# Three token segments of 6, 6 and 5 tiles instead of two of 9 and 8, the first ranked and scattered inside the front

## The chip, the cores and the metric

The kernel runs on one core of a Trainium2 chip. The metric is the device time of one execution, in microseconds (us). The engines have these names in the profile: PE is the matmul engine (PEld its weight loads), DVE the vector engine, ACT the scalar engine, POOL the general engine that issues the indexed DMAs here, SP the engine that issues most plain DMAs. Each runs its own queue of instructions in order and meets the others through semaphores.

## The reference

A small vision transformer block on 128 images: a patch embedding gives 17 tokens of 192 values per image, then comes a linear attention, then a sparse pair of expert layers.

```python
emb = jnp.einsum('bpd,ed->bpe', patches, W) + b + pos
h = concatenate([cls_tok, emb])
h = h + attn(layernorm(h))          # elu+1 linear attention, 12 heads
x = layernorm(h)
w_fk = topk_softmax(x @ W_fk + b_fk, emb_fk)   # 4 of 128 neurons
w_rk = topk_softmax(x @ W_rk + b_rk, emb_rk)   # 4 of 128 neurons
hh  = einsum('bsnr,bsn->bsr', einsum('bsd,ndr->bsnr', x, f_know), w_fk)
out = einsum('bsnd,bsn->bsd', einsum('bsr,nrd->bsnd', hh, r_know), w_rk)
return h + out
```

There are 128 x 17 = 2176 tokens, all in float32. Only 4 of the 128 neurons of each layer count for a token, so the kernel sorts the token copies by neuron and multiplies each neuron's matrix with its own tokens only.

## The kernel before

**The front** runs 19 tiles of 7 images (119 tokens) through a software pipeline. In step `i` each engine works on the embedding of tile `i`, the attention of tiles `i-1` to `i-3`, the logits of tile `i-4` and the top-4 selection of tile `i-5`; so there are 24 steps, 0 to 23, the last ones with less and less in them. The steps 6 to 17 are a hardware loop. On DVE a step begins with the attention result (line 897), the maxima (905) and the second layer norm (911, signal `x2_ready`); on PE it holds the attention scores (521), the transpose of that norm (529, waits for `x2_ready`), the projection (545), and the logits (587) near its end.

**Tokens in tiles of 128.** `TILES` is 17. The selected neurons of all tokens are written to memory and come back as masks `M[t]` and running sums `MPRE[t]`. `rank(t)` (PE, lines 480 to 485, six matmuls) counts for each token its place among the tokens of its neuron, `slots(t)` (DVE, lines 876 to 890) turns that into row numbers `IDX`, and `spread_x(t)` (POOL, line 1157) scatters the 128 tokens with four indexed DMAs, one for each of the four neurons, into the sorted tensor `xs`.

**Segments.** `CUTS` splits the tiles in segments, each with its own `xs`, `ys`, `zs`. Within a segment each of the 128 neurons has a fixed block of 32 rows, and what does not fit goes to spare blocks. A chunk is 512 rows, so 8 chunks are fixed in every segment, and `SPARES` more are added for the worst case: `(K*n-K)//32*32` rows for `n` tokens. Segments of 9 and 8 tiles have 8+9 and 8+8 chunks, 33 in all. `count(s)`, `blocks(s)` and `slack(s)` work out the blocks before the ranks of a segment can be read; `ETAB` holds the spare blocks' neurons.

**Experts.** Stages FEAT[s] (x to h) and REST[s] (h to out) run as FEAT0, FEAT1, REST0, REST1. A chunk is two units; a unit is 128 x 2 rows, transposed on PE (633), copied by ACT (769), multiplied on PE (655), copied out by ACT (777). SP loads and stores chunks (415, 420). Spare chunks need their neurons' matrices copied into place (`WS`, line 344), by DVE in `beside(...)` and by ACT in turn. FEAT[s] starts when all scatters of its segment have landed (`x_sent[s]`). The upper half of `f_know` overwrites the front's memory; SP issues its two DMAs (409, `f_in_upper`) once the front's last tile has been selected (`z_done`, `idx_kept`, `negmax`), just ahead of the first row loads in its queue. `r_know` is loaded after the last FEAT stage.

**POOL after FEAT** gathers each token's four rows (1161), DVE combines them (1096 to 1102), POOL scatters the result for REST (1157): `gather(t)` goes two tiles ahead of `spread_h(t)`. At the end it gathers the four results per token again and DVE adds them (1120).

## Time before, and how the profile is read

| | us |
|---|---|
| time before, median of 3 runs | 623.89 (623.32 to 624.05) |
| the profiled execution, its own time | 625.64 |
| its span, first to last instruction | 623.4 |
| mean granted PE clock | 0.829 of full |

Times in the rows count from the span's start. A row of the timeline is: start, duration, engine, line, operation, what is written and read, how many merged, and in brackets how long the engine sat idle before it and what ended that. In a row of the windows view the granted clock of PE, the DMA share and GB/s stand last. The windows shown run from a stage's first matmul to its last. A slice of the page is 15.6 us.

### The profile page before, as it was taken

To read this page: it belongs to the slowest core of one execution; us is meant where nothing else is said; L and a number is where in the kernel's file an instruction comes from. 1 tells how busy PE (TensorE), PEld (TensorE's weight loads), DVE (VectorE), ACT (ScalarE), POOL (GpSimd) and SP (SyncE) were. 2 spreads that over 40 slices of the span, in tenths; PEclk is the share of its full clock that TensorE was granted. 3 is DMA by queue.
4 is the path that set the end of the run, shared out by engine and by line. 5 is a ranking of instruction groups with operands and counts; after the bars stand their busy time and mean duration, and the time that the engine had idled before them with its cause. 6 is when DMAs were issued, how large, how long until landed. Compare 5 with 4: busy or idle time off the path is not lost.

```text
span 623.4 us, 16487 instructions
## 1 busy us (share of the span) xinstructions
PE 425.2 (68%) x5550; PEld 309.9 (50%) x5550; DVE 334.4 (54%) x1257; ACT 250.8 (40%) x743; POOL 360.1 (58%) x578
## 2 busy tenths in 40 slices
PE   2899999999999848268995899300577528774000
PEld 2778888888887524156674667200234204332000
DVE  2558788888888769737331844100523225661332
ACT  0334443544445210037773676300488615753000
POOL 1225354554644587777304777776777777741773
PEclk9899999999999555579998899855699958897555
DMA  8112558676673359978765678699788637884332
GB/s 220 48 37 62 175 162 255 213 245 209 233 244 105 96 150 216 274 246 244 218 195 178 180 246 242 184 428 422 246 262 273 201 109 223 288 275 143 91 98 57
DMA packets 60727, 124.56 MB, mean 200 GB/s; under 512 B 13351, under 2 KB 31317, under 8 KB 59957
## 3 DMA queue, kind: packets, MB, share of 16 engines
q1 hardware_dynamic: 46325, 88.43, 45.2%
q0 software_dynamic: 10880, 22.30, 12.0%
q10 hardware_dynamic: 3456, 12.98, 6.0%
q8 instruction: 37, 0.61, 0.4%
q14 instruction: 29, 0.24, 0.1%
HBM read 71.74 MB, written 51.94 MB: 198 GB/s over the span
## 4 chain that ended last, share of the span: by engine, by line
POOL 27%; PE 13%; issue 11%; DMA 8%; ACT 4%; DVE 3%; ACTq 1%; POOLq 0%; DVEq 0%; SPq 0%
POOL G L1161 15%; POOL xs L1157 12%; PE PB L655 8%; PE PB L633 4%; DMA zs<-ROOM 2%; DMA G<-ys,IDX 2%; DMA xs<-X,IDX 1%; ACT XBT L769 1%; ACT ROOM L344 1%; ACT ROOM L777 1%; ACTq L331 1%; ACT W L344 1%; DMA H<-xs 1%; DMA ROOM<-xs 0%; DMA G<-zs,IDX 0%
## 5 line engine op out<-in xcount | busy, mean ns | idle before, releaser
L655 PE MATMUL PB<-W,XBT 96*32 96x128 f32 (+1 forms) x2080 | 100.5, 325 | 29.2 <-ACT XBT L769 20.0
L1161 POOL DMA_INDIRECT G<-ys,IDX x68 | 66.0, 970 | 51.7 <-DMA ys<-H 31.3
L1161 POOL DMA_INDIRECT G<-zs,IDX x68 | 65.4, 962 | 38.7 <-issue 38.4
L655 PEld LDWEIGHTS PB<-W,XBT 96*32 96x32 f32 (+1 forms) x2080 | 56.1, 115 | 58.9 <-ACT XBT L769 29.9
L1157 POOL DMA_INDIRECT xs<-HSTG,IDX x68 | 67.1, 986 | 22.8 <-issue 20.4
L1157 POOL DMA_INDIRECT xs<-X,IDX x68 | 67.6, 995 | 21.7 <-issue 19.5
L769 ACT COPY XBT<-PB 96x512 f32<-96x512 f32 (+1 forms) x132 | 63.1, 478 | 32.7 <-PE PB L633 30.3
L633 PE MATMUL PB<-CST,ROOM 128*128 128x128 f32 x132 | 31.5, 328 | 59.5 <-issue 46.6
L1143 POOL TENSOR_TENSOR W<-W 119x1 f32<-119x1 f32 x38 | 8.6, 227 | 98.6 <-DVE W L946 82.7
L1120 DVE SCALAR_TENSOR_TENSOR H<-G,WT,H 128x192 f32<-128x192 f32 x68 | 28.5, 419 | 60.7 <-DMA G<-zs,IDX 58.9
L633 PE MATMUL PB<-CST,H 128*96 128x128 f32 x264 | 44.3, 295 | 21.2 <-DMA H<-xs 21.2
L633 PEld LDWEIGHTS PB<-CST,ROOM 128*128 128x128 f32 x132 | 14.7, 154 | 82.0 <-issue 63.8
L344 DVE COPY ROOM<-W 96x256 f32 x140 | 33.0, 301 | 41.1 <-PE PB L655 32.4
L1096 DVE TENSOR_SCALAR HSTG<-G,WT 128x128 f32<-128x128 f32 x17 | 5.2, 309 | 89.9 <-DMA G<-ys,IDX 89.9
L344 ACT COPY W<-W 128x192 f32 x112 | 31.0, 351 | 50.0 <-DMA W<-rknow 43.5
L513 PE MATMUL PB<-W 128*119 128x192 f32 x228 | 44.5, 350 | 7.2 <-DMA W<-xt 7.2
L777 ACT COPY ROOM<-PB 128x384 f32<-128x384 f32 x66 | 31.7, 480 | 32.6 <-PE PB L655 25.6
L633 PEld LDWEIGHTS PB<-CST,H 128*96 128x96 f32 x264 | 27.5, 132 | 34.7 <-issue 28.5
L513 PEld LDWEIGHTS PB<-W 128*119 128x119 f32 x228 | 40.2, 198 | 7.1 <-DMA W<-bias 7.1
L344 DVE COPY W<-W 128x192 f32 x160 | 33.5, 280 | 15.2 <-issue 7.9
L950 DVE TENSOR_TENSOR W<-PB,CST 119x476 f32<-119x476 f32 x57 | 36.6, 643 | 0.4 <-PE PB L521 0.4
L777 ACT COPY H<-PB 128x256 f32<-128x256 f32 x66 | 24.5, 371 | 29.4 <-PE PB L655 23.0
(164 smaller groups left out, 889.0 us busy)
## 6 DMA issues: line engine op xcount, KB each, us to landing
H<-xs SPq DMA_DIRECT2D x33, 384.0 KB
zs<-ROOM SPq DMA_DIRECT2D x33, 384.0 KB
W<-rknow SPq DMA_DIRECT2D x4, 3072.0 KB, 25.5
ys<-H SPq DMA_DIRECT2D x33, 256.0 KB
ROOM<-xs SPq DMA_DIRECT2D x33, 256.0 KB
W<-xt SPq DMA_DIRECT2D x19, 357.0 KB, 4.3
xs<-G ACTq DMA_DIRECT2D x12, 544.0 KB, 3.9
W<-fknow SPq DMA_DIRECT2D x16, 384.0 KB, 6.0
```

Source lines behind the costliest of these rows:

```text
L331: return nc.values_load_multi_w_load_instructions(ETAB[0:1, st.rest + 2 * st.seg, 4 * k:4 * k + 8], engines=[kind], min_val=0, max_val=(NN ...
L344: last = copy(st.WS[k % len(st.WS)][:, b * st.wcol:(b + 1) * st.wcol], W[0:st.m, ds(starts[b], st.wcol)])
L513: last = mm(PE_E, XT[:, j, k], WT[:, k], start=(k == 0), stop=(k == KC - 1))
L633: last = tr(PB[g % 2][0:st.m, t * 128:(t + 1) * 128], st.XB[:, c % NX, at:at + st.m], ID)
L655: last = mm(PB[2 + (n + 1) % 4][b * BS:(b + 1) * BS, g * st.n:(g + 1) * st.n], XBT[0:st.m, n % 2, col:col + BS], w[:, at:at + st.n], start ...
L769: nc.scalar.copy(XBT[0:st.m, n % 2, 0:width], PB[n % 2][0:st.m, 0:width]).then_inc(S["rows_T_evac"], 1)
L777: nc.scalar.copy(st.YB[:, g % 2, u % 2 * 2 * st.n:(u % 2 + 1) * 2 * st.n], PB[2 + (n + 1) % 4][:, 0:2 * st.n]).then_inc(S["mm_evac"], 1)
L950: V.tensor_tensor(SM[:, r].rearrange("p c e t -> p (c e) t"), PE_S[r].rearrange("p c e t -> p (c e) t"), IMASK.rearrange("p (o t) -> p o t ...
L1120: last = V.scalar_tensor_tensor(H[:, t], G[:, j, k], WT128[:, t, 1, k:k + 1], H[:, t], ALU.mult, ALU.add)
L1143: GP.tensor_tensor(c(0), MV[:, m, 1:2], LNC[:, 1:2], ALU.add).then_inc(S[s], 1)
L1157: pool.indirect_dma_start(out=dst, out_offset=bass.IndirectOffsetOnAxis(ap=IDX[:, t, q, k:k + 1], axis=0), in_=src, in_offset=None).then_i ...
L1161: pool.indirect_dma_start(out=G[:, t % 3, k, 0:cols], out_offset=None, in_=src, in_offset=bass.IndirectOffsetOnAxis(ap=IDX[:, t, q, k:k + ...
```

## The change

`CUTS` becomes (0, 6, 12, 17). The segments then have 8+6, 8+6 and 8+5 chunks, 41 in all, and there are three FEAT and three REST stages. `FIRST` is 17: `rank(i-17)` stands at the end of PE's step `i` for `i` from 17 to 23, `slots(i-17)` at the end of DVE's step `i`, so that seven tiles (0 to 6) are ranked in the front; before, there were four, with `rank(0)` at the head of step 20, `rank(1)` to `rank(3)` at the ends of steps 20 to 22, and `slots(i-20)` on DVE one step behind. POOL scatters tile 0 in two halves in steps 17 and 18, and one tile in each of steps 19 to 23. `blocks(0)` moves from step 18 to 15. Ranks 10 to 16 are issued between the units of FEAT0, one after each third unit. The weight homes of FEAT0 shrink from 5 to 4 sets; FEAT0's order begins with four fixed chunks. The weight copies of DVE are distributed anew over combine() and finish(). POOL no longer drains its two-tile lead at a segment's end.

```diff
-CUTS = (0, 9, TILES)
+CUTS = (0, 6, 12, TILES)
-ORDERS[0] = [0, 1] + [c for c in ORDERS[0] if c > 1]
+HALF = FIXED // 2
+ORDERS[0] = list(range(HALF)) + [c for p in zip(range(FIXED, FIXED + HALF), range(HALF, FIXED)) for c in p] + list(range(FIXED + HALF, CHUNKS[0]))
-EARLY = 4
+EARLY = CUTS[1] + 1
+FIRST = NT - 2
-ZPARTS = 12
+ZPARTS = 8
...
+        def ranked(t):
+            return 2 if t < 3 else 3 + t % 3 if t < EARLY else 6 + t % 2
...
+                    if isinstance(i, int) and i > FIRST:
+                        pe.wait_ge(S["rank_read"], i - FIRST)
...
-                if isinstance(i, int) and NT < i < NT + EARLY:
-                    if i == NT + 1:
+                if isinstance(i, int) and i >= FIRST:
+                    pe.wait_ge(S["act_qk"], min(i, NT))
+                    if i == FIRST + 3:
                         pe.wait_ge(S["s_masked"], 3 * NT)
-                    rank(i - NT)
+                    rank(i - FIRST)
...
-                    if st is FEAT[0] and u < 4:
-                        pe.wait_ge(S["rank_read"], TILES - 3 + u)
-                    if st is FEAT[0] and u == 4:
+                    if st is FEAT[0] and u == 2 * HALF:
                         pe.wait_ge(S["f_in_upper"], 32)
...
+                    if st is FEAT[0] and u % 3 == 2 and EARLY + 3 + u // 3 < TILES:
+                        rank(EARLY + 3 + u // 3)
...
-                if isinstance(i, int) and i > NT:
-                    if i == NT + 1:
-                        dve.wait_ge(S["slack0_kept"], 1)
-                    slots(i - NT - 1)
+                if isinstance(i, int) and i >= FIRST:
+                    dve.wait_ge(S["slack_kept"], seg(i - FIRST) + 1)
+                    slots(i - FIRST)
...
-                if i == NT + 1:
+                if i == FIRST:
                     pool.wait_ge(S["zeroed"], 16 * ZPARTS * NS)
-                    pool.wait_ge(S["x2_in0"], 16 * CUTS[1])
-                if i > NT:
-                    spread_x(i - NT - 1)
+                    pool.wait_ge(S["x2_in0"], 16 * LOADED)
+                    spread_x(0, range(0, K // 2))
+                elif i == FIRST + 1:
+                    spread_x(0, range(K // 2, K))
+                elif i > FIRST + 1:
+                    spread_x(i - FIRST - 1)
```

The DVE queue where step 18 turns into step 19, before: the attention scaling, then the next step's first operations, down to the second norm that PE waits for. RA, SV and IDX belong to `slots`.

```order
L990 TENSOR_TENSOR W<-W 96x238 [waits den_done,ks_ready]
L897 TENSOR_TENSOR W<-PB,W 96x238 [waits proj_done,o_done,rd_kept]
L905 MAX W<-W 119x8 [waits consts_in,log_evac]
L905 MAX W<-W 119x8
L911 TENSOR_SCALAR W<-H,W 119x192 [waits x2T_done,x2_out0,rstd2]
```

The same turn after the change, at the end of step 19 into step 20 (the lines are 13 further down).

```order
L1003 TENSOR_TENSOR W<-W 96x238 [waits den_done,ks_ready]
L889 SCALAR_TENSOR_TENSOR RA<-PB,G 128x256 [waits slots_sorted,rank_done,slack_kept]
L891 TENSOR_TENSOR RA<-PB,RA 128x256 [waits raised]
L894 MAX SV<-RA 128x8 [waits rank_read]
L894 MAX SV<-RA 128x8
L898 CAST KEY<-SV 128x8 [waits idx_ready,slots_sorted]
L900 TENSOR_SCALAR KLO<-KEY 128x8 [waits key_ready]
L901 TENSOR_SCALAR KHI<-KEY 128x8
L903 SCALAR_TENSOR_TENSOR IDX<-KLO,KHI 128x8 [waits key_split]
L910 TENSOR_TENSOR W<-PB,W 96x238 [waits proj_done,o_done,rd_kept]
```

Eight instructions of `slots`, the first of which waits for the rank at the end of PE's same step, now stand between one step's attention work and the next step's norm.

PE where step 17 turns into step 18, after the change: the logits, the six matmuls of `rank(0)`, and the next step's first transpose.

```order
L591 MATMUL PB<-W 119x256 [waits mid_evac]
L487 MATMUL PB<-ROOM,UB 128x256 [waits act_qk]
L488 MATMUL PB<-ROOM,ONES 128x256
L489 MATMUL PB<-ROOM,UB 128x256
L490 MATMUL PB<-ROOM,LIFT 128x256
L491 MATMUL PB<-ROOM,ONES 128x256
L492 MATMUL PB<-TAGS,ONES 128x256
L508 MATMUL PB<-CST,W 96x119 [waits s_masked,y_ready]
```

Before, the logits there were followed by two pairs of small matmuls of `count(0)` and then by the transpose. The rank is new in steps 17 to 19.

## Rows read from the trace of the kernel before

**Rows 1.** The page: DVE's busy tenths, PE's clock (40 slices); the chain.

```profile
DVE  2558788888888769737331844100523225661332
...
PEclk9899999999999555579998899855699958897555
...
POOL 27%; PE 13%; issue 11%; DMA 8%; ACT 4%; DVE 3%; ACTq 1%; POOLq 0%; DVEq 0%; SPq 0%
```

**Rows 2.** Windows FEAT0, FEAT1, REST0, REST1: length, busy PE, PEld, DVE, ACT, POOL.

```profile
270.00:330.60 60.60, 56.08 (x1224) 42.20 (x1224) 28.08 (x111) 40.31 (x99) 25.30 (x25) 0.97 0.72 218
335.30:396.30 61.00, 54.42 (x1152) 40.73 (x1152) 30.93 (x116) 40.54 (x103) 46.66 (x48) 0.94 0.69 210
442.90:504.00 61.10, 44.42 (x612) 21.85 (x612) 24.14 (x101) 41.21 (x132) 46.52 (x48) 0.89 0.69 222
514.30:569.40 55.10, 44.48 (x576) 21.80 (x576) 31.83 (x116) 33.87 (x104) 31.66 (x33) 0.86 0.72 235
```

**Rows 3.** Timeline of PE, the expert stages: starts, and the waits inside.

```profile
270.04 1.91 PE L633 MATMUL PB<-CST,H 128*96 128x128 f32 x8 [16.40 <-DMA H<-xs]
...
274.40 1.08 PE L655 MATMUL PB<-W,XBT 96*32 96x128 f32 x32
...
275.98 1.08 PE L655 MATMUL PB<-W,XBT 96*32 96x128 f32 x32
...
499.57 2.32 PE L655 MATMUL PB<-W,XBT 128*32 128x192 f32 x24 [6.37 <-DVE W L344]
...
514.33 1.11 PE L633 MATMUL PB<-CST,ROOM 128*128 128x128 f32 x4 [10.57 <-DMA ROOM<-xs]
```

**Rows 4.** Timeline of POOL: segment 0's last scatter, first gathers, last gather.

```profile
259.60 0.97 POOL L1157 DMA_INDIRECT xs<-X,IDX  x1 [0.30 <-issue]
...
333.86 0.98 POOL L1161 DMA_INDIRECT G<-ys,IDX  x1 [31.25 <-DMA ys<-H]
...
574.01 0.94 POOL L1161 DMA_INDIRECT G<-zs,IDX  x1 [18.30 <-issue]
...
613.36 0.95 POOL L1161 DMA_INDIRECT G<-zs,IDX  x1 [0.31 <-issue]
```

**Rows 5.** Timeline of SP: the upper half of f_know, FEAT0's first row loads.

```profile
229.52 0.81 SPq L409 DMA_DIRECT2D W<-fknow  x2
266.33 1.31 SPq L415 DMA_DIRECT2D H<-xs  x3
```

**Rows 6.** From issue to landing: line 409 (f_know, 2 DMAs), line 444 (r_know, 4 DMAs).

```profile
DMA to landing us min/median/max: 18.5/24.9/31.3
...
DMA to landing us min/median/max: 16.0/25.5/36.8
```

**Rows 7.** Timeline of PE in the front's steps 18 to 22.

```profile
184.68 0.41 PE L529 MATMUL PB<-CST,W 119*96 119x119 f32 x2
...
193.76 0.41 PE L529 MATMUL PB<-CST,W 119*96 119x119 f32 x2
...
200.29 0.27 PE L480 MATMUL PB<-ROOM,UB 128*128 128x256 bf16 x1
...
201.05 1.08 PE L521 MATMUL PB<-W 32*119 32x238 f32 x12
...
205.44 0.96 PE L565 MATMUL PB<-W 96*128 96x119 f32 x4 [1.79 <-DVE W L970]
...
212.18 0.63 PE L529 MATMUL PB<-CST,W 119*96 119x119 f32 x2
...
218.73 0.63 PE L529 MATMUL PB<-CST,W 119*96 119x119 f32 x2 [0.75 <-DVE W L911]
```

**Rows 8.** Timeline of DVE: one slots(), and the last tile's selection.

```profile
220.24 0.42 DVE L876 SCALAR_TENSOR_TENSOR RA<-PB,G 128x256 f32<-128x256 f32 x1
...
222.18 0.22 DVE L890 SCALAR_TENSOR_TENSOR IDX<-KLO,KHI 128x8 int32<-128x8 int32 x1
...
225.19 0.15 DVE L941 CAST W<-W 119x8 f32<-119x8 uint32 x1
```

More of the change, by code:

```diff
@@ L605, in _ @@
             pe.wait_ge(S["rd_kept"], NT)
+            pe.wait_ge(S["slack_kept"], 2)
+            count(2)
+            pe.wait_ge(S["log_evac"], NT)
             rank(EARLY)
[L607 to L622 removed]
+            pe.wait_ge(S["nb_ready"], 1)
+            pe.wait_ge(S["rank_read"], EARLY)
+            mm(PB[5][:, 0:2 * NS], UIB[:], NB[:], start=True, stop=True).then_inc(S["base_done"], 1)
+            pe.wait_ge(S["nbr_ready"], 3)
+            slack(2)
+            rank(EARLY + 1)
+            pe.wait_ge(S["ge_ready"], 1)
+            for p in range(2 * NS):
+                last = mm(FIRSTS[p], UB[:, NN - 1:NN], GE[:, p], start=True, stop=True)
+            last.then_inc(S["etab_done"], 1)
+            rank(EARLY + 2)
             def experts(st):
@@ L782, in weights @@
                     if p < st.sets // 2 and st.by_act(2 * p):
+                        if st is FEAT[0] and half == 0:
+                            act.wait_ge(S["etab_ready"], 1)
+                            act.wait_ge(S["slots_sorted"], EARLY + 1)
+                            act.wait_ge(S["sorted_ready"], 1)
+                            act.wait_ge(S["f_in"], 16 * PARTS)
+                            act.wait_ge(S["f_in_upper"], 32)
+                            act.wait_ge(x_sent[0], 16 * K * CUTS[1])
                         if half == 0:
@@ L799, in experts @@
                     weights(pair(u) + AHEAD, 0)
-            act.wait_ge(S["slots_sorted"], TILES)
-            act.wait_ge(S["f_in"], 16 * PARTS)
-            act.wait_ge(S["f_in_upper"], 32)
             for st in FEAT + REST:
-                if st.rest and st.seg == 0:
+                if st is REST[0]:
                     act.wait_ge(S["r_in"], 64)
-                else:
+                elif st is not FEAT[0]:
                     act.wait_ge(x_sent[st.seg], 16 * K * (CUTS[st.seg + 1] - CUTS[st.seg]))
+                    act.wait_ge(S["slots_sorted"], TILES)
                 experts(st)
@@ L1022, in _ @@
             last.then_inc(S["ge_ready"], 1)
-            for t in range(EARLY + 2, CUTS[1]):
-                slots(t)
-            dve.wait_ge(S["slack1_kept"], 1)
-            for t in range(CUTS[1], TILES):
-                slots(t)
             def beside(st, done, steps):
@@ L1039, in _ @@
             V.reciprocal(ZS[:], ZS[:]).then_inc(S["z_inverted"], 1)
-            dve.wait_ge(S["etab_ready"], 1)
-            dve.wait_ge(S["f_in"], 16 * PARTS)
-            dve.wait_ge(S["f_in_upper"], 32)
-            dve.wait_ge(x_sent[0], 16 * K * CUTS[1])
-            beside(FEAT[0], 0, 4)
+            slots(EARLY + 1)
             dve.wait_ge(S["exped"], 1)
@@ L1079, in _ @@
             dve.wait_ge(S["sorted_ready"], 1)
-            for part in range(1, 4):
-                beside(FEAT[0], part, 4)
+            slots(EARLY + 2)
+            late = TILES - EARLY - 3
+            for part in range(late):
+                if EARLY + 3 + part == CUTS[2]:
+                    dve.wait_ge(S["slack_kept"], 3)
+                slots(EARLY + 3 + part)
+                if part == 0:
+                    dve.wait_ge(S["etab_ready"], 1)
+                    dve.wait_ge(S["f_in"], 16 * PARTS)
+                    dve.wait_ge(S["f_in_upper"], 32)
+                    dve.wait_ge(x_sent[0], 16 * K * CUTS[1])
+                beside(FEAT[0], part, late)
             def combine(t):
@@ L1126, in _ @@
             for t in range(TILES):
-                if t < CUTS[1]:
-                    beside(REST[1], t, CUTS[1])
+                if t < 4:
+                    beside(REST[1], t, 4)
+                elif t < 10:
+                    beside(REST[2], t - 4, 6)
                 finish(t)
@@ L1153, in rstd, with scatter @@
                 GP.tensor_tensor(c(5), c(3), c(1), ALU.mult).then_inc(S["rstd" + s[4]], 1)
-            def scatter(dst, t, q, src, signal):
-                for k in range(K):
+            def scatter(dst, t, q, src, signal, places=range(K)):
+                for k in places:
                     pool.indirect_dma_start(out=dst, out_offset=bass.IndirectOffsetOnAxis(ap=IDX[:, t, q, k:k + 1], axis=0), in_=src, in_offset=None).then_inc(signal, 16)
@@ L1209, in _ @@
             pool.wait_ge(S["sorted_ready"], 1)
-            for s in range(NS):
-                FEAT[s].all_stored(pool)
-                for t in range(CUTS[s], CUTS[s + 1] + 2):
-                    if t < CUTS[s + 1]:
-                        if t >= 3:
-                            pool.wait_ge(S["h_ready"], t - 2)
-                        gather(t, 0, ys_d[s], R, S[f"y_in{t % 3}"])
-                    if t >= CUTS[s] + 2:
-                        spread_h(t - 2)
+            for t in range(TILES):
+                if t in CUTS:
+                    FEAT[seg(t)].all_stored(pool)
+                if t >= 3:
+                    pool.wait_ge(S["h_ready"], t - 2)
+                gather(t, 0, ys_d[seg(t)], R, S[f"y_in{t % 3}"])
+                if t >= 2:
+                    spread_h(t - 2)
+            spread_h(TILES - 2)
+            spread_h(TILES - 1)
             for t in range(TILES):
```

151 lines of the change are left out of this document (70 added, 81 removed).

## The prediction

> **What bounds the kernel now.** I read the page's chain first: POOL has 27% of it and PE 13% [rows 1]. Then the windows of the four expert stages: each takes 55 to 61 us, PE is busy for 44 to 56 of them, at nearly the full clock [rows 2]. Their edges give the gaps: FEAT1 begins 4.7 us after FEAT0's last matmul, REST0 46.6 us after FEAT1's, while `r_know` is loaded [rows 2]. Last the timelines of PE and POOL, for what starts each stage. FEAT0 begins at 270.0, when its rows have landed; REST1 at 514.3, after a wait of 10.6 us for rows that POOL's scatters release, and a wait of 6.4 us for a weight copy stands near REST0's end [rows 3]. So PE's stages lie end to end, and POOL holds them up only between REST0 and REST1. In front of them stands the scatter of segment 0, whose last DMA is issued at 259.6; behind them the gather of the last segment, 32 DMAs from 574.0 to 613.4, and 10.0 us more to the span's end at 623.4 [rows 4]. I count the path through PE: start of FEAT0, FEAT stages, load, REST stages, tail.
>
> **FEAT stages.** 33 chunks are 66 units; 41 chunks are 82. FEAT0 took 60.6 us for 34 units, which is 1.78 a unit with its starts and small waits; FEAT1 61.0 for 32, which is 1.91 with a 3 us wait for a weight copy behind combine(0). That copy is now made ahead of combine(0), so I take 1.78 for all: 82 x 1.78 = 146.0. The seven late ranks are six matmuls each; at full clock six last 0.76 (from 200.29 to 201.05) [rows 7]: 5.3 us. Two stage boundaries of 4.7 instead of one: 9.4. Together 160.7. Before it was 396.3 - 270.0 = 126.3. **+34.4.** The floor is the undisturbed unit, 1.58 from one unit's matmuls to the next one's [rows 3]: 129.6 + 5.3 + 9.4 and 2 for the starts, 146.3, **+20**. The late ranks' readers on DVE stand before weight copies that wait for PE; going through the units I find each rank's predecessor read at least two units before PE asks, so I add no wait. If one did wait, it would cost about the 3 us seen in FEAT1, and a slow stretch behind it.
>
> **The load of r_know** is not touched: 46.6.
>
> **REST stages.** REST0 took 61.1 for 34 units, 52.5 without the 6.4 us wait and the 2 us around it: 1.55 a unit. REST1 took 1.72. I take the middle, 1.64: 82 x 1.64 = 134.5, and two boundaries of 5: 144.5. Before it was 569.4 - 442.9 = 126.5, with some 19 us of waiting for POOL in it. **+18.0.** That POOL no longer holds PE up follows from its own sum: from the first gather on it needs 17 tiles of 8 DMAs at 1.27 = 173 us before the last h is scattered, while REST2, which needs it, starts 160 + 47 + 90 us after FEAT0 does. There is a wait of about 10 us for combine(12), because DVE now waits for `r_know` ahead of it; it lies in that slack. I take 1.5 a unit, just under REST0's, as the floor: 133, **+6.5**.
>
> **The tail.** The last segment has 5 tiles, 20 gathers instead of 32. At (613.36 - 574.01) / 31 = 1.27 each [rows 4]: **-15.2.** The gathers of the earlier segments lie beside REST.
>
> **The start of FEAT0.** Two things gate it. One is the scatter: 24 DMAs instead of 36, and begun three steps earlier. The other is SP's queue. The two DMAs of `f_in_upper`, issued at 229.5, took 18.5 and 31.3 us, so they landed at 248.0 and 261.2; the rows were requested at 266.3, after them [rows 5, 6]. `r_know`'s four equal DMAs of the same queue, issued together, landed 16.0 to 36.8 us later, one after the other [rows 6]: the queue serves one transfer and then the next. So row loads that are requested earlier stand behind `f_in_upper`, and FEAT0 starts when that has landed, plus about 2 us. By the Trainium skill, page DMA: Bandwidth & Descriptors, section Queues, rings and completion order, descriptors on each DMA engine are consumed in ring order; the staggered landings agree with that.
>
> `f_in_upper` is issued when the front's last tile has been selected, on DVE at 225.3 [rows 8] and copied by POOL behind it. So the front's own length decides. DVE is over 8 tenths busy in the steady steps [rows 1]; a slots() takes 2.2 us from its first to its last start, 2.4 with the end [rows 8]. In steps 17 to 19 it is new, and it waits for a rank that ends 0.8 us after the logits. PE's transpose at line 529 waits for the norm behind it. Step by step, for that transpose: in step 18 it moves from 184.7 to 187.0 (slots 182.1 to 184.5, then 2.4 us of DVE work; `blocks(0)`, 0.9, is gone). In step 19 from 193.8 to 198.0, with a gap of 2.4 us on PE. A gap of 1.8 us at 205.4 was followed by half clock [rows 7], and the slices from 203 to 265 show it [rows 1]; I count 2.5 us for that here. In step 20 slots(2) ends at 210.7, and the transpose moves to 211.8, +9.8. From here slots and rank are in one step, so the chain norm, transpose, logits, rank (1.3 at half clock), slots, norm is closed: 10.5 us for step 21 with its `blocks(1)`, 9.5 for step 22, where transposes at 212.2 and 218.7 show 6.5 now [rows 7]. They move to 227 and 236. The last tile is selected at 247 instead of 225.3, `f_in_upper` is issued at 247.4 (before, POOL's scatters held it to 229.5), and lands at 279. FEAT0 starts at 281 instead of 270.0: **+11**. Bounds: if DVE's idle time takes up all but three slots (7.3 - 4.5, with two more us of ranks), the delay is 5, landing 266, start 268: -2. If row loads overtook `f_in_upper` as well, the gate would be the scatter: its last DMA with a delay of 5 at 239, landing 6.7 later, 3.7 for the load: 250, -20.
>
> **The sum.** 11 + 34.4 + 0 + 18.0 - 15.2 = +48.2 us. On the profiled execution: span 623.4 + 48.2 = 671.6, its own time 625.6 + 48.2 = 673.8. The median of the runs is 1.75 us below the profiled one, so I predict 672.1.
>
> **Rivals.**
> - *The front is hardly delayed.* DVE hides most slots, FEAT0 starts at 268. For it: DVE has nearly 2 tenths idle in each step [rows 1]. Against: slots waits for a rank at the end of the same step. 672.1 - 13 = 659. Chance 0.17.
> - *Row loads are not behind f_in_upper.* Then with the delayed front segment 0 is scattered at 258.5 and PE starts at 262, with some 3 us wait for `f_in_upper` at unit 8: 672.1 - 16 = 656. Against it: the staggered landings. Chance 0.14.
> - *The stages run at their floor and start early: faster.* 20 + 6.5 - 15.2 = +11.3 with no change at the start. It is faster only if FEAT0 starts over 11 us earlier, before 258.7; at 250 it gives 623.9 - 8.7 = 615. For it: the undisturbed units in FEAT0. Against: the queue and the front both speak for a start after 258. Chance 0.07.
> - *The late ranks stall FEAT0.* If each of seven waits 3 us for DVE and loses the clock for a while (5 us each), it is +35: 707. For it: DVE's copies wait for PE and PE's rank for DVE. Chance 0.10.
> - *No change* within 0.2%, about what a measurement of this kernel can tell: 0.01, a chance meeting of the terms.
>
> That leaves 0.51 for the forecast, within 665 to 690. The range that should hold the time 8 times in 10 reaches from 645 to 690: it holds the first two rivals, and leaves out the floor and the stalls. Slower 0.92, same 0.01, faster 0.07.
>
> **What the changed profile would show.** FEAT0's first transpose on PE near 281, with a DMA landing ahead of it; `f_in_upper` issued near 247; line 529's counterpart in the last steps spaced by 9.5 to 10.5 us, each waiting for DVE; half clock from step 19; three FEAT stages of about 55, 50 and 46 us; REST stages of 46, 46 and 43 us with gaps of 5; no PE wait for POOL's scatters; the last 20 gathers behind the last store. Wrong would make it: rows that land before `f_in_upper`; a front that keeps its pace; units well under 1.6 us; a POOL that is still late for a REST stage.

## The result, and the profile after

The changed kernel takes 675.0 us (median of 4 runs, 670.7 to 680.2); the kernel before took 623.7 beside it. The ratio is 1.084, with a 95% interval of 1.079 to 1.089. The prediction was 672.1, within 645 to 690. The profiled execution took 673.57, its span is 671.8. An execution can fall into a slower state of the chip: three of the four executions of experiment 1, its profiled one among them, and two of the four of experiment 4 did, so these two totals stand without a ratio and nothing is worked out from them.

The page of the changed kernel answers to [rows 1] (DVE's busy tenths and PE's granted clock in 40 slices of 16.8 us, then the chain by engine and by line):

```profile
DVE  2568767788787548216654505410023326066122
...
PEclk9999989999998555569988997996559979979955
...
PE 24%; DMA 16%; ACT 9%; issue 6%; POOL 5%; ACTq 2%; SPq 2%; DVE 1%; POOLq 0%; DVEq 0%
PE PB L661 16%; PE PB L641 7%; DMA W<-rknow 5%; DMA xs<-X,IDX 4%; DMA H<-xs 3%; DMA zs<-ROOM 3%; POOL G L1177 3%; ACT W L351 2%; ACT XBT L777 2%; ACT ROOM L351 2%; POOL xs L1173 2%; ACT ROOM L785 1%; ACTq L338 1%; ACT H L785 1%; DMA ROOM<-xs 1%
```

POOL had 27% of the chain (the work that ended last, followed back) and has 5%; PE went from 13% to 24%, and transfers stand in second place. The six expert stages, in windows as in [rows 2] (start:end, length, then busy time of PE, PEld, DVE, ACT and POOL, granted clock, share of the DMA engines, GB/s):

```profile
291.07:347.70 56.63, 53.34 (x1050) 38.84 (x1050) 28.43 (x120) 34.82 (x87) 27.58 (x28) 0.95 0.72 207
352.41:403.20 50.79, 47.24 (x1008) 35.54 (x1008) 17.83 (x68) 34.50 (x87) 38.09 (x39) 0.94 0.70 215
407.82:454.60 46.78, 43.54 (x936) 32.79 (x936) 15.55 (x58) 30.56 (x75) 35.59 (x37) 0.95 0.69 215
499.67:543.60 43.93, 35.38 (x504) 17.95 (x504) 15.35 (x64) 31.25 (x100) 27.29 (x28) 0.94 0.71 234
548.46:589.60 41.14, 34.69 (x504) 18.12 (x504) 13.00 (x48) 30.43 (x95) 22.11 (x23) 0.95 0.75 250
593.83:632.90 39.07, 33.17 (x468) 17.16 (x468) 21.16 (x74) 24.63 (x74) 22.37 (x24) 0.92 0.77 251
```

From these edges the whole difference can be booked, term by term of the prediction:

| term | before | after | difference | predicted |
|---|---|---|---|---|
| FEAT0's first transpose | 270.0 | 291.1 | +21.1 | +11 |
| FEAT stages with boundaries | 126.3 | 163.5 | +37.2 | +34.4 |
| gap with `r_know` | 46.6 | 45.1 | -1.5 | 0 |
| REST stages with boundaries | 126.5 | 133.2 | +6.7 | +18.0 |
| REST's end to the span's end | 54.0 | 38.9 | -15.1 | -15.2 |
| sum | 623.4 | 671.8 | +48.4 | +48.2 |

The sum is right to a fraction of a microsecond, and two of its terms are not: one is 10 too small, the other 11 too large. FEAT is 2.8 above its term.

**The start.** PE's attention matmuls in the front's loop show that something before the late ranks had already cost time (timeline of PE: start, length, line, what the idle time ahead of it ended with; the first and a later one):

```profile
75.29 1.18 PE L523 MATMUL PB<-W 32*119 32x238 f32 x12 [0.93 <-issue]
...
152.19 1.08 PE L523 MATMUL PB<-W 32*119 32x238 f32 x12 [0.58 <-issue]
```

Before, the same line starts at 75.31 and at 144.24. The seven steps between take 68.9 us there and 76.9 here: most of them 10.5 to 10.8 instead of 9.85, and one 13.0 (from 86.13 to 99.08). The waits of ACT between 60 and 160 us (us in total, times, longest) name where: 16.4 us, up to 2.4 at a time, at the copy of line 709, with nothing in the profile that it waited for; the kernel before shows 9.4 in nine times there, none over 1.7.

```profile
ACT W L709 <- issue: 16.4, 8, 2.4
```

Ahead of that copy stand the DMAs that zero the sorted tensors, which ACT issues at the end of each step: one step of the changed kernel, then one of the kernel before.

```profile
117.92 1.82 ACTq L753 DMA_DIRECT2D xs<-G  x3
...
93.23 0.84 ACTq L743 DMA_DIRECT2D xs<-G  x2
```

Then come the five transposes of line 529 that [rows 7] stand for, which the prediction had worked out one by one:

```profile
195.19 0.38 PE L529 MATMUL PB<-CST,W 119*96 119x119 f32 x2 [1.03 <-DVE H L937]
206.31 0.41 PE L529 MATMUL PB<-CST,W 119*96 119x119 f32 x2 [1.79 <-DVE W L924]
219.37 0.64 PE L529 MATMUL PB<-CST,W 119*96 119x119 f32 x2 [3.04 <-DVE W L924]
234.85 0.63 PE L529 MATMUL PB<-CST,W 119*96 119x119 f32 x2 [3.84 <-DVE W L924]
243.63 0.63 PE L529 MATMUL PB<-CST,W 119*96 119x119 f32 x2 [2.99 <-DVE W L924]
```

Predicted were 187.0, 198.0, 211.8, 227 and 236. Each comes 7.6 to 8.3 us later, about the 8 us that the loop had lost. Last the gate of FEAT0, on SP, in the chain (start, length, step) and on PE, which answers to [rows 4, 5, 6]:

```profile
256.50 0.85 SPq L416 DMA_DIRECT2D W<-fknow  x2
```

```profile
DMA to landing us min/median/max: 18.0/24.6/31.3
```

```profile
259.20 24.82 DMA xs<-X,IDX
284.10 6.83 DMA H<-xs
```

```profile
291.07 1.91 PE L641 MATMUL PB<-CST,H 128*96 128x128 f32 x8 [25.55 <-DMA H<-xs]
```

The last scatter of segment 0 took 24.82 us from its issue to its landing. Before, the same step took 6.65. It now lies beside the 6 MB of `f_in_upper`, issued 2.7 us ahead of it. The second DMA of the 6 MB, issued at 256.9, landed 31.3 us later, at 288.2; the rows, requested at 284.1, landed at 290.9.

### The profile page after: what moved, and what is told of

Read it like the earlier page. It is cut to its first block, busy times and chain, and to the rows that moved or that the text cites. A ratio compares the mean times of both kernels' runs of the same rounds, so it can differ in the third digit from the quotient of the medians.

```text
span 671.8 us, 18374 instructions
## 1 busy us (share of the span) xinstructions
PE 468.0 (70%) x6424; PEld 343.7 (51%) x6424; DVE 327.2 (49%) x1241; ACT 283.9 (42%) x834; POOL 360.8 (54%) x578
## 3 DMA queue, kind: packets, MB, share of 16 engines
q1 hardware_dynamic: 50933, 98.89, 46.6%
## 4 chain that ended last, share of the span: by engine, by line
PE 24%; DMA 16%; ACT 9%; issue 6%; POOL 5%; ACTq 2%; SPq 2%; DVE 1%; POOLq 0%; DVEq 0%
PE PB L661 16%; PE PB L641 7%; DMA W<-rknow 5%; DMA xs<-X,IDX 4%; DMA H<-xs 3%; DMA zs<-ROOM 3%; POOL G L1177 3%; ACT W L351 2%; ACT XBT L777 2%; ACT ROOM L351 2%; POOL xs L1173 2%; ACT ROOM L785 1%; ACTq L338 1%; ACT H L785 1%; DMA ROOM<-xs 1%
## 5 line engine op out<-in xcount | busy, mean ns | idle before, releaser
L661 PE MATMUL PB<-W,XBT 96*32 96x128 f32 (+1 forms) x2848 | 129.1, 315 | 27.0 <-ACT XBT L777 26.1
L661 PEld LDWEIGHTS PB<-W,XBT 96*32 96x32 f32 (+1 forms) x2848 | 77.0, 114 | 61.8 <-ACT XBT L777 39.1
L777 ACT COPY XBT<-PB 96x512 f32<-96x512 f32 (+1 forms) x164 | 78.4, 479 | 57.1 <-PE PB L641 54.5
L641 PE MATMUL PB<-CST,H 128*96 128x128 f32 x328 | 55.9, 298 | 35.4 <-DMA H<-xs 35.4
L641 PE MATMUL PB<-CST,ROOM 128*128 128x128 f32 x164 | 37.6, 317 | 54.3 <-issue 45.1
L351 DVE COPY W<-W 128x192 f32 x152 | 30.7, 273 | 76.9 <-PE PB L661 45.2
L641 PEld LDWEIGHTS PB<-CST,H 128*96 128x96 f32 x328 | 34.7, 133 | 51.6 <-issue 39.8
L785 ACT COPY ROOM<-PB 128x384 f32<-128x384 f32 x82 | 39.3, 481 | 31.9 <-PE PB L661 20.0
L785 ACT COPY H<-PB 128x256 f32<-128x256 f32 x82 | 30.4, 371 | 33.6 <-PE PB L661 31.8
L558 PE MATMUL PB<-W 96*96 96x119 f32 x304 | 37.1, 278 | 0.0
L558 PEld LDWEIGHTS PB<-W 96*96 96x96 f32 x304 | 36.3, 174 | 0.2
```

The costliest lines, as they stand in the source:

```text
L351: last = copy(st.WS[k % len(st.WS)][:, b * st.wcol:(b + 1) * st.wcol], W[0:st.m, ds(starts[b], st.wcol)])
L558: last = mm(PE_QK[:, m], WQKV[:, cc, m * HC:(m + 1) * HC], YT[:, ja, cc], start=(cc == 0), stop=(cc == 1))
L641: last = tr(PB[g % 2][0:st.m, t * 128:(t + 1) * 128], st.XB[:, c % NX, at:at + st.m], ID)
L661: last = mm(PB[2 + (n + 1) % 4][b * BS:(b + 1) * BS, g * st.n:(g + 1) * st.n], XBT[0:st.m, n % 2, col:col + BS], w[:, at:at + st.n], start ...
L777: nc.scalar.copy(XBT[0:st.m, n % 2, 0:width], PB[n % 2][0:st.m, 0:width]).then_inc(S["rows_T_evac"], 1)
L785: nc.scalar.copy(st.YB[:, g % 2, u % 2 * 2 * st.n:(u % 2 + 1) * 2 * st.n], PB[2 + (n + 1) % 4][:, 0:2 * st.n]).then_inc(S["mm_evac"], 1)
```

## The experiments

All ratios are to the kernel before on the same chip; its medians there were 622.1 to 624.1. Times inside a kernel are from its one profiled execution.

**1. The zeroing earlier.** ACT zeroed two buffers in twelve steps, two DMAs in each; now three in eight, three in each. This kernel issues the third buffer's in steps 2 to 5:

```
-                    for t, n in zip(xs_d, ROWS):
+                    for t, n in zip(xs_d[0:2], ROWS):
...
+                if isinstance(i, int) and 2 <= i < 6:
+                    act.wait_ge(S["zero_set"], 1)
+                    words = ROWS[2] * D // 128 // ZPARTS
+                    for q in (2 * i - 4, 2 * i - 3):
...
```

> The change zeroes three row buffers with 24 DMAs in eight steps of the front (three issued by ScalarE in each), where the kernel before zeroes two with 24 DMAs in twelve steps (two in each). Here segment 2's eight zero DMAs are issued in steps 2 to 5, two in each, so that steps 6 to 13 issue two again. Theory: ScalarE's third issue in each of those steps is what stretched them, from 9.9 to 10.9 us, so step 14 starts about 8 us earlier on TensorE (144 instead of 152.2 us), FEAT0 starts 8 us earlier (283 instead of 291 us) and the total is near 667 us. Rival A: steps 2 to 5 pay the same issues back there, and FEAT0 starts within 2 us of where it did; total 673 to 675. Rival B: the stretch of 8 us comes from the eight rank and slot preparations of the front and not from the zeroing; then steps 6 to 13 stay at 10.9 us.

Measured: 671.2 us (657.7 to 672.7). The loop is back at its old pace:

```profile
144.10 1.08 PE L523 MATMUL PB<-W 32*119 32x238 f32 x12
...
198.20 0.63 PE L529 MATMUL PB<-CST,W 119*96 119x119 f32 x2 [1.79 <-DVE W L930]
...
285.57 1.91 PE L641 MATMUL PB<-CST,H 128*96 128x128 f32 x8 [24.96 <-DMA H<-xs]
```

The steps take 9.85 us again, so the third DMA in each was what lengthened them: three issues took ACT 1.82 us, two take 0.84. Of the 8.0 us that the loop of the changed kernel lost, one step of 13.0 us holds 2.3 that are no part of this; in eight other kernels of the study with the same zeroing the line is at 149.8 to 155.4 at this point, seven of them at 151.4 or earlier. So the zeroing costs the loop some 5.7 us. Rivals A and B fall.

FEAT0 starts 5.5 us earlier, not 8, and that is not because of the one long step. The lead of 8.1 us still stands at the second of the last five transposes (198.20 against 206.31). It shrinks to 4.3 in the step behind it, which takes 16.85 us here and 13.07 in the changed kernel (experiment 1, then the changed kernel; the granted clock is the third number from the end):

```profile
198.20:215.05 16.85, 14.51 (x90) 11.98 (x90) 8.88 (x36) 4.39 (x14) 6.74 (x14) 0.60 0.25 73
...
206.30:219.37 13.07, 10.02 (x91) 8.64 (x91) 9.48 (x36) 4.25 (x14) 7.13 (x14) 0.82 0.33 94
```

The same work was done at a granted clock of 0.60 instead of 0.82. Experiment 4, whose front is the changed kernel's, shows the same: 149.82 in the loop, 16.5 us at 0.59 in that step, the last transpose at 243.76. Its lead of 2.4 us is gone there. So a lead from the loop is not carried whole to FEAT0, and the 5.5 us are what this edit was seen to be worth there. The total tells nothing more exact: the four executions reach from 657.7 to 672.7.

**2. The slots behind the norm.**

```
                     V.tensor_tensor(row(H, i), PE_E, BIASE[:, 0], ALU.add).then_inc(S["emb_evac"], 1)
+                if isinstance(i, int) and i > FIRST:
+                    dve.wait_ge(S["slack_kept"], seg(i - FIRST - 1) + 1)
+                    slots(i - FIRST - 1)
...
-                if isinstance(i, int) and i >= FIRST:
-                    dve.wait_ge(S["slack_kept"], seg(i - FIRST) + 1)
-                    slots(i - FIRST)
...
+            dve.wait_ge(S["slack_kept"], 2)
+            slots(EARLY - 1)
```

> The slots of segment 0's tiles (five dependent VectorE instructions and their waits for each tile) are moved within VectorE's step of the last five front steps, from its end, ahead of the next step's work, to a place behind the tensor_tensor that hands over the embedding, so that they stand behind the instruction that TensorE waits for. Theory: the front's last five steps are stretched because those slots stand ahead of the masks and norms that TensorE's transposes wait for; the interval between those transposes on TensorE falls from 12.2 us to 10 or 11, the last of them moves from 243.6 to about 235 us, and FEAT0 starts 6 to 10 us earlier; total 665 to 669 us. Rival: VectorE is simply full in these steps (its work for a step is longer than before by the slots, wherever they stand); then the last transpose stays within 2 us of 243.6, FEAT0 starts within 2 us of 291, total 673 to 675 us.

Measured: 667.7 us, ratio 1.072 (1.067 to 1.078), 7 us less than the changed kernel. The last transpose and the start of FEAT0:

```profile
235.82 0.63 PE L529 MATMUL PB<-CST,W 119*96 119x119 f32 x2 [1.42 <-DVE W L924]
...
284.27 1.91 PE L641 MATMUL PB<-CST,H 128*96 128x128 f32 x8 [27.64 <-DMA H<-xs]
```

The transpose came 7.8 us earlier than the 243.63 of the changed kernel. This front runs 2.4 us ahead before the edit acts (149.82 in the loop), which leaves 5.4 for the edit; but experiment 4's front was equally far ahead and reached its last transpose at 243.76, and against that one the edit brings 7.9. So its share lies between the two. PE's waits there fell from 3 or 4 us to about 1.5. The order inside DVE's step, not its load alone, delayed the front.

**3. The rows ahead of the 6 MB.**

```
-            for q in (2, 3):
-                sp.dma_start(W[0:HC, q * 8192:(q + 1) * 8192], ...).then_inc(S["f_in_upper"], 16)
+            sp.wait_ge(S["x2_ready"], NT)
+            sp.wait_ge(S["h_out"], 16 * NT)
+            sp.wait_ge(x_sent[0], 16 * K * CUTS[1])
...
                 for c in range(NX):
                     load(c)
+                if st is FEAT[0]:
+                    for q in (2, 3):
+                        sp.dma_start(W[0:HC, q * 8192:(q + 1) * 8192], ...).then_inc(S["f_in_upper"], 16)
```

> SyncE waits for segment 0's scatters and issues FEAT0's first three row loads ahead of the two DMAs of the knowledge table's upper half, 6 MB together, that stood ahead of them. Theory: segment 0's last scatter takes 24.8 us to land only because it shares the DMA engines with those 6 MB, and the rows land behind them for the same reason. Then this scatter lands 6 to 8 us after its issue at 259.2, the rows are requested near 266 us, FEAT0's first transpose starts near 270 us instead of 291, and the stage then waits once, in its spare chunks, for weights from the upper half (lands about 300 us): FEAT0 ends 5 to 15 us earlier than now (347.7) and the total is 660 to 670 us. Rival A: the late scatter is slow by itself (its own queue of software descriptors is backed up); it still takes over 20 us to land, and the upper half lands after that: slower, 680 to 700 us. Rival B: TensorE's wait for the upper half in the stage gives back all of it: 672 to 677 us.

Measured: 676.8 us, ratio 1.085 (1.079 to 1.092): rival B. The last scatter, issued at 259.35, had landed at 261.94, when the rows were requested, in at most 2.6 us instead of 24.8. FEAT0 began at 265.76. Its next load then stood behind the 6 MB (chain, then PE):

```profile
267.71 31.98 DMA H<-xs
```

```profile
299.73 1.09 PE L644 MATMUL PB<-CST,H 128*96 128x128 f32 x4 [20.14 <-DMA H<-xs]
```

The theory named the transfer rightly and the place of the new wait wrongly: it is not for weights from the upper half but for rows in SP's own queue, which landed at 299.7, behind the 6 MB (the second DMA landed 34.3 us after its issue at 263.8, at 298.1). The wait only changes its victim.

**4. All late ranks ahead of FEAT0.**

```
             last.then_inc(S["etab_done"], 1)
-            rank(EARLY + 2)
+            for t in range(EARLY + 2, TILES):
+                rank(t)
...
-                    if st is FEAT[0] and u % 3 == 2 and EARLY + 3 + u // 3 < TILES:
-                        rank(EARLY + 3 + u // 3)
...
```

> All seven late ranks stand on TensorE ahead of FEAT0 instead of between its units, and all their slots on VectorE ahead of the first copy of weights. Theory: the ranks cost only TensorE's own time in the stage, seven of them by 0.86 us; ahead of FEAT0 they lie in the wait for the rows, so FEAT0 takes 50 to 52 us instead of 56.7 and the total falls by about 5 us, to 669 or 670 us; GpSimd's idle time of 21 us ahead of the scatter of tile 10 goes, with no effect of its own. Rival A: the ranks between the units fill waits of TensorE in the stage, and the total stays at 674 to 676 us. Rival B: VectorE's slots ahead of the weight copies delay the first spare weights, and the stage waits for them: total over 677 us.

Measured: 675.5 us (663.9 to 679.5), too wide for a verdict. In the profile FEAT0 lasts 54.0 us instead of 56.6:

```profile
290.68:344.70 54.02, 47.75 (x1008) 35.60 (x1008) 13.29 (x61) 34.81 (x87) 20.13 (x21) 0.94 0.73 216
```

The seven ranks cost the stage 2.6 us, half of what their matmuls last; so the theory and rival A each hold by half. That the ranks do not stall the stage is shown; the total is left open.

**5. 33 chunks in three segments.** This kernel leaves out part of the work: each stage handles only its first 11 chunks instead of 14, 14 and 13, and the rows of the others are gathered as zeros. It is there to price the chunks, and is otherwise experiment 4's kernel.

```
+DONE = 11
+FULL = CHUNKS
+ORDERS = [[c for c in o if c < DONE] for o in ORDERS]
+CHUNKS = [DONE] * NS
+LEFT = [DONE - FIXED] * NS
...
```

> Leaves out part of the work: each expert stage of each pass handles only its first 11 chunks (0 to 10), 33 in a pass as in the kernel before, instead of 14, 14 and 13; the left-out chunks' rows are zeroed in the front by six more DMAs and gathered as zeros. The late ranks stand ahead of FEAT0, as in the run with the ranks before. Everything else, three segments and their boundaries too, is as changed. Theory: the chunks are what the change costs beyond the front and the boundaries: 16 units less in each pass at 1.58 (FEAT) and 1.5 (REST) is 25 and 24 us, and some waits for copied weights fewer; total 675 - 49 = 620 to 628 us, and about as much as the kernel before. Rival A: part of the stages' time is per stage, not per unit (starts, first weights, last stores); then the total falls by 35 to 40 only, to 635 to 640. Rival B: with shorter stages GpSimd's gathers and scatters hold up REST stages (they need 173 us from the first gather to the last scatter), and the total stays over 640.

Measured: 639.8 us, ratio 1.030 (1.023 to 1.038), at the edge between rival A (635 to 640) and rival B (over 640), and clear of the theory's 620 to 628. Between the profiled executions of experiment 4 and of this kernel the span falls from 671.4 to 637.1: 34.3 us, not 49. Its chain by line begins:

```profile
by line: PE PB L667 10.0%; POOL G L1188 9.5%; issue 9.0%; POOL xs L1184 6.4%; DMA W<-rknow 5.8%; PE PB L647 4.9%; DMA xs<-X,IDX 3.8%; DMA zs<-ROOM 1.7%; DMA ys<-H 1.4%; DMA ROOM<-xs 1.4%; DMA G<-zs,IDX 1.1%; DMA G<-ys,IDX 1.1%; DMA H<-xs 1.
```

POOL is back on it with 16%, as rival B has it. PE waits in the second and third stage for copies that DVE makes behind combine, 4.9 and 7.0 us in all, where experiment 4 shows no such wait, and the granted clock is down to 0.79 in the second (the window runs to the third's first matmul):

```profile
336.03:389.50 53.47, 43.69 (x792) 32.03 (x792) 16.59 (x62) 25.66 (x60) 38.01 (x41) 0.79 0.61 185
```

```profile
408.97 1.08 PE L667 MATMUL PB<-ROOM,XBT 96*32 96x128 f32 x16 [3.92 <-DVE ROOM L356]
```

From FEAT0's start to the request of FEAT2's last store it saves 10 us (440.2 - 289.2 against 451.7 - 290.7), from REST0's start to the end 23 (637.1 - 485.3 against 671.4 - 496.3). So the eight more chunks, with some 34 us, are the largest part of the change's cost. The FEAT stages gave back 10 us of the 25 expected and REST 23 of 24, so what the theory overrated is FEAT, where DVE's copies and the clock took their part.

**6 to 8. Packet size and queue of the 6 MB.** The upper half in eight DMAs with 8 KB per partition row instead of two with 32 KB (6), the two as they are on ACT's queue (7), both together (8):

```
-            for q in (2, 3):
-                sp.dma_start(W[0:HC, q * 8192:(q + 1) * 8192], f_d[:, q * 8192:(q + 1) * 8192]).then_inc(S["f_in_upper"], 16)
+            for q in range(8, 16):
+                sp.dma_start(W[0:HC, q * 2048:(q + 1) * 2048], f_d[:, q * 2048:(q + 1) * 2048]).then_inc(S["f_in_upper"], 16)
...
```

> The knowledge table's upper half (6 MB) is loaded by eight DMAs of SyncE with 8 KB in a row of each partition, instead of two with 32 KB, in the same place. Theory: a scatter's small packets take turns with the other queue's packets on each DMA engine, one for one, so their delay goes with the size of those; the last scatter of segment 0 then lands under 12 us after its issue at 259.2 (24.8 with 32 KB), and the rows are requested near 268 instead of 284.1. These rows stand behind the table on SyncE's own queue and still land near 290, so FEAT0's start and the total stay within 3 us: 672 to 677. Rival A: the engines serve the 6 MB first whatever the packets' size: the scatter still takes over 20 us. Rival B: the rows share the engines too, and FEAT0 starts 8 us or more earlier.

> The two DMAs of the table's upper half are issued by ScalarE (another queue) instead of SyncE, with 32 KB in a row as now. Theory: the last scatter still takes over 20 us to land, since its packets still take turns with those of 32 KB; the rows, requested near 284, land in about 7 us as now; total within 3 us of the changed kernel, 672 to 677. Rival: SyncE's queue is what delayed the scatter (or the rows); then FEAT0 starts over 8 us earlier and the total is under 668.

> The table's upper half is loaded by eight DMAs of ScalarE (another queue than the rows') with 8 KB in a row. Theory: both the scatter and then the row loads take turns with 8 KB packets; the scatter lands under 12 us, the rows are requested near 268 and land 3 to 8 us later, FEAT0 starts between 271 and 280 us instead of 291; at its spare chunks (unit 8, some 14 us on) it waits a few us for weights of the upper half, which lands near 290; the stage ends 5 to 12 us earlier and the total is 662 to 670 us. Rival A: ScalarE's issues (eight by about 1 us) delay what it does for the tables of the blocks and the stage gains nothing: 672 to 677. Rival B: the wait for the upper half inside the stage takes all back: the same total, but with FEAT0's first transpose near 275 and a wait of 15 us in it.

| kernel | scatter to landing | rows requested | FEAT0 | us | ratio |
|---|---|---|---|---|---|
| changed | 24.8 | 284.1 | 291.1 | 675.0 | 1.084 |
| 6: 8 KB, SP | 8.7 | 265.8 | 283.8 | 669.3 | 1.074 (1.068 to 1.080) |
| 7: 32 KB, ACT | 24.2 | 283.6 | 290.8 | 674.4 | 1.084 (1.078 to 1.090) |
| 8: 8 KB, ACT | 8.7 | 265.5 | 276.4 | 665.6 | 1.071 (1.063 to 1.078) |

The chains of 6 and 8 at that place:

```profile
257.08 8.66 DMA xs<-X,IDX
265.82 17.86 DMA H<-xs
```

```profile
256.63 8.74 DMA xs<-X,IDX
265.85 15.32 DMA H<-xs
```

The row of 8 in this chain is a later load, for a matmul at 281.2; the first rows had let PE start at 276.4:

```profile
276.37 1.92 PE L636 MATMUL PB<-CST,H 128*96 128x128 f32 x8 [13.40 <-DMA H<-xs]
```

The scatter's delay goes with the shape of the transfer beside it (fewer, longer rows: 24.8 and 24.2 us; more, shorter ones: 8.7 in both), whatever queue that is in. The length of the rows and the number of DMAs were changed together. By the Trainium skill, page DMA: Bandwidth & Descriptors, section Queues, rings and completion order, each DMA engine takes turns between its queues packet by packet. The landing times agree with that.

With short rows the engines also moved more in the same time, at the same busy share (changed kernel, then experiment 6; the last two numbers are DMA share and GB/s):

```profile
262.00:282.00 20.00, 2.45 (x13) 1.10 (x13) 10.93 (x36) 1.11 (x7) 14.51 (x15) 0.50 1.02 235
...
262.00:282.00 20.00, 1.39 (x6) 0.55 (x4) 8.84 (x26) 1.04 (x7) 12.81 (x13) 0.50 1.02 327
```

I had 6 as no gain, and it gained 6 us. Of the 7.3 us at FEAT0, 2.1 are no part of the edit: the upper half was issued at 254.4 here, not at 256.5. From that issue to FEAT0 it is 29.4 us instead of 34.6. Part of these 5.1 us is that in the changed kernel the rows, requested so late, landed 2.7 us behind the 6 MB; the rest fits the higher rate. Experiments 6 and 8 also tell a shared engine from a shared queue: rows requested at nearly the same time let PE start 18.0 us later with the 6 MB ahead of them in SP's queue, and 10.9 us later with the 6 MB in ACT's. With no such transfer it is 3.9 (experiment 11). So the place in the queue costs 7 us here, and the transfer beside them 7 more even from another queue. Kernel 8's start of FEAT0 and total lie where its theory has them; its rows took 11 us and not 3 to 8.

**9. All three repairs of the start** (1, 2 and 8).

> Three edits together: segment 2's zero DMAs in steps 2 to 5, the slots behind the instruction that TensorE waits for, and the table's upper half on ScalarE's queue with 8 KB in a row. Theory: all three act on one path, the start of FEAT0, and add up: the last of the front's transposes at 228 us (235.8 without the zeroing edit, 243.6 with none), the scatter of segment 0 done near 256, FEAT0's first transpose at 262 to 268 us and the total at 650 to 656. Rival A: with the front this short, GpSimd's scatters (1.27 us each) become what the start waits for, and the third edit gains less: FEAT0 at 270 to 276, total 658 to 664. Rival B: a shorter front loses the clock for longer: total over 664.

Measured: 654.5 us, ratio 1.051 (1.046 to 1.056), FEAT0 at 266.2. The three together gain 20.5 us on the changed kernel, and start FEAT0 24.9 us earlier. Experiments 2 and 8 alone gained 7.3 and 9.4, which leaves 3.8 for the zeroing if the gains add up, as the theory says; experiment 1 cannot check that. The kernel is still 32 us above the one before, near the 34 us of experiment 5's chunks.

**10. REST's weight copies all on DVE.**

```
-                self.share = (3, 3, 3, 2, 2, 3)[n]
+                self.share = (3, 3, 3, 99, 99, 99)[n]
```

> In the REST stages all weight copies are VectorE's; ScalarE, which now has 120 of the 272, has none, and only turns the rows and evacuates the products. Theory: a REST unit is paced by ScalarE, and takes longer where it copies weights as well; the extra chunks of the change carry no copies (272 copies of 192 columns in both kernels), which is why the mean unit fell from 1.64 to 1.49 us. Then without copies on ScalarE the three REST stages take 36 to 42 us instead of 43.9, 41.1 and 39.1, and the total falls by 4 to 9 us, to 666 to 671. Rival A: TensorE's own time (0.86 to 1.5 us of matmuls and the transposes in a unit) paces the unit whatever ScalarE does: 673 to 677. Rival B: VectorE's copies come late beside combine and finish, and TensorE waits for them: over 677.

Measured: 661.6 us, ratio 1.063 (1.057 to 1.069), 13 us less, more than the 4 to 9 expected. The three stages:

```profile
499.73:537.00 37.27, 34.28 (x504) 18.09 (x504) 24.77 (x112) 20.20 (x55) 25.30 (x26) 0.94 0.80 265
542.10:581.20 39.10, 35.50 (x504) 18.40 (x504) 21.09 (x89) 20.29 (x56) 22.69 (x23) 0.92 0.80 267
585.23:621.50 36.27, 31.83 (x468) 16.59 (x468) 26.38 (x98) 18.22 (x50) 22.69 (x24) 0.95 0.81 273
```

They fell from 124.1 to 112.6, and ACT's busy time in the first from 31.25 to 20.20. PE's waits for the rows that ACT turns fell from 19.8 us in the three stages to 10.0. A unit in which it does not wait costs 1.15 us, in both kernels (here the starts 505.82 and 506.97):

```profile
505.82 0.86 PE L661 MATMUL PB<-W,XBT 128*32 128x192 f32 x16
...
506.97 0.86 PE L661 MATMUL PB<-W,XBT 128*32 128x192 f32 x16
```

So ACT holds up part of REST's units, and its copies are half of that. Rival A falls by its own number, B by the waits that are not there: PE waited for no copy in these stages.

**11. The kernel before with 8 KB rows**, the diff of kernel 6 alone.

> The kernel before the change, with the table's upper half loaded by eight DMAs with 8 KB in a row instead of two with 32 KB. Theory: there the upper half is issued at 229.5 and lands at 261, and segment 0's last scatter is issued at 259.6, after most of it, and lands in 6.7 us; smaller packets have nothing to free, and the time stays within 2 us of 624. Rival: earlier scatters or late stores wait behind the 32 KB packets there too, and FEAT0 starts 3 us or more earlier: 617 to 621, the fastest of all.

Measured: 617.4 us (10 runs), ratio 0.992 (0.989 to 0.995): the rival. Its chain has the last scatter landing in 2.33 us where [rows 4] has one that took 6.65, and FEAT0 starts at 265.1 instead of 270.0:

```profile
258.75 2.33 DMA xs<-X,IDX
261.16 3.80 DMA H<-xs
```

The 32 KB rows had left POOL's queue a backlog that outlived the transfer. The 6 MB had landed at 261.2 (the second DMA, issued at 229.9, after 31.3 us). In the 5 us behind that the engines of the kernel before moved 345 GB/s, which is 1.7 MB or some 17 scatters of 96 KB, while POOL issued four; no rows had been requested yet. In this kernel, beside the last scatter, they moved 84:

```profile
261.25:266.25 5.00, 0.00 (x0) 0.00 (x0) 0.72 (x4) 0.33 (x1) 3.78 (x5) 0.50 0.94 345
...
258.75:261.08 2.33, 0.00 (x0) 0.00 (x0) 2.16 (x10) 0.19 (x1) 1.94 (x2) 0.50 0.24 84
```

**12. The kernel before with both finds**: `self.share = (4, 3, 2, 99)[n]` beside the 8 KB rows.

> The kernel before the change with both finds: the upper half in rows of 8 KB, and REST1's weight copies all on VectorE (REST0's are left shared, since TensorE already waits 6.3 us there for one of VectorE's, and the stage is followed by a wait for GpSimd anyway). Theory: a REST unit is paced by ScalarE, REST1 takes 48 to 51 us instead of 55, and with the 5 us of the packets the time is 611 to 615 us. Rival A: VectorE, which also finishes segment 0's tiles in that stage, delivers weights late, and nothing is gained over the packets alone: 616 to 619. Rival B: GpSimd's gathers of the first segment's rows are delayed by VectorE's later finishes, and the tail grows: over 619.

Measured: 614.3 us, ratio 0.988 (0.986 to 0.991). REST1, up to the landing of its last store, lasts 48.5 us (508.8 to 557.3) instead of 54.4 in kernel 11. The total is 3 us lower than that kernel's, but their intervals overlap, so the second find is shown by the stage and not by the total. This is the fastest version of the study, 1.2% faster than the kernel before and 61 us faster than the changed one.

## Why the prediction was right, and where it was not

**The bound and the path** were read rightly: PE's stages lie end to end, and the sum over start, FEAT, load, REST and tail is the whole difference. POOL's 5% of the chain are the last gathers. Its wait for combine(12) (8.2 us, where I had 10) and the tile that waited 21 us for a late rank cost PE nothing: between the REST stages PE waits 4.9 and 4.2 us, no more than the boundary I had priced.

**Start of FEAT0, +11, was +21.1.** The term that failed is what stands ahead of the front's last steps. The zeroing has no term in the prediction, though three DMAs instead of two in each ACT step lengthened the loop by 5.7 us. Experiment 1 takes back 4.9 us at the last transpose and 5.5 at FEAT0. In all the last transpose came 7.6 us late (243.6 for 236), and `f_in_upper` was issued 9.1 late (256.5 for 247.4) and landed at 288.2. The last part is what came behind: I took the rows as waiting behind `f_in_upper` and FEAT0 as starting 2 us after it. They did wait for it (in experiment 3 one load behind it took 32 us), but there is a second wait: the scatter that lets them be requested took 24.8 us. I had priced a scatter at the 6.7 of the kernel before. The two waits lie over each other, so that FEAT0 started 2.9 us behind the landing of `f_in_upper`, where I had 2.

The front's working step by step looks better than it was. Its times fit the profile to half a microsecond once the loop's 8 us are added, but two of them do not follow from it: from 211.8, the steps of 10.5 and 9.5 us lead to 222.3 and 231.8, and not to the 227 and 236 that it goes on with. The measured spacings there are 15.5 and 8.8 us, so the sign "spaced by 9.5 to 10.5" was wrong. With its own steps the working gives FEAT0 at 277 and a time of 668. The slots are also a little shorter than I read them, 1.94 and 2.16 us in [rows 8] for my 2.2 and 2.4. And the same front reached its last transpose between 241.1 and 245.7 in other kernels of the study, so half a microsecond is finer than one execution can show.

**FEAT, +34.4, was +37.2.** The unit came out at 1.85 us (163.5 less 9.3 for boundaries and 2.6 for the ranks, by 82 units), not 1.78, which is 5.5 us more; the ranks cost half their price, which is 2.7 less.

**REST, +18.0, was +6.7.** The mis-sized term is the unit's price. I took the middle of REST0's and REST1's, 1.64; measured are 133.2 less 9.1, by 82: 1.51, my floor. The unit itself did not change. In stretches at full clock between the stages' starts and ends (kernel before, then after; 18 matmuls make a unit) it is 1.51 and 1.49 us:

```profile
447.00:493.00 46.00, 37.01 (x550) 18.62 (x542) 17.51 (x73) 36.22 (x117) 35.03 (x37) 0.99 0.79 254
...
505.00:543.60 38.60, 30.50 (x466) 15.55 (x464) 10.63 (x45) 28.49 (x91) 24.82 (x26) 1.00 0.75 246
```

What made REST1's 1.72 was what lay around its units: 2.3 us of waiting for rows at 560.6, a clock of 0.64 from 560 to the end and of 0.83 between 530 and 540. I had taken the waits out of REST0 and left them in REST1. PE was busy 1.35 us a unit before, at a stage clock of 0.89 and 0.86 [rows 2], and 1.26 after, at 0.92 to 0.95; that alone is 7 of the 10 us. ACT's copies do not explain the miss: both kernels copy the same 272 blocks of weights in this pass, over 66 units and over 82, and PE's waits for the rows ACT turns are the same for a unit, 15.4 us in 66 and 19.8 in 82. Experiment 10 shows what the copies cost, which is another matter.

**Load and tail**, 0 and -15.2, were -1.5 and -15.1.

**The rivals.** A front that is hardly delayed: no, it was delayed by about what was worked out, and by the zeroing beside it. Rows not behind `f_in_upper`: no, by experiments 3, 6 and 8. Late ranks that stall FEAT0: no, 2.6 us in all. Early start: no. The forecast's total is right by luck: 10.1 and 2.8 us too little cancel 11.3 and 1.5 too much, which no step of the working foresaw.

What stays open: the total effect of experiment 4, how much of the cost in experiment 5 the lower clock hides, and why the clock falls earlier in the front of experiments 1 and 4.

## What to carry to other kernels

A mean price per unit holds the waits and the slow clock of the stage it was read from: take the price from an undisturbed stretch, and price the disturbances by themselves. Count the instructions per step, not only in all: 24 zeroing DMAs in both kernels, but three in a step instead of two, cost the loop 5.7 us. A sum that comes out right says little about its terms; book them one by one. And ask of every small transfer on the path what large one lies beside it on the same engines: to cut a 6 MB load into rows of 8 KB was worth 5 to 6 us in both kernels, for six more issues.

## What the hardware showed beyond expectation

An indexed scatter of 96 KB took 24.8 us to land beside a 6 MB transfer with 32 KB rows, 8.7 beside the same bytes with 8 KB rows, and at most 2.6 with no such transfer (experiments 3 and 6). The engines moved 235 GB/s with the long rows and 327 with the short ones, both at a busy share of 1.02. Even where it was issued as the large transfer ended, it took 6.65 us, and 2.33 with small rows (experiment 11). The queue that issued the large transfer made no difference to it (24.2 us, experiment 7).
